# State space stage: its norm inside its preparation, group by group; relu and closing in the PSUM bank; projection ahead of the sums; norm lag of three groups

## The chip, the cores and the metric

The kernel runs on one core of a Trainium2 chip. The metric is the device time of one execution in microseconds. The core's engines work side by side and wait for one another by semaphores: TensorE (PE in the profile, its weight loads PEld), VectorE (DVE), ScalarE (ACT), GpSimd (POOL) and SyncE (SP), whose queue starts the transfers.

## What is computed

Two decoder layers over x, 16 sequences of 128 steps by 256 channels, in fp32. Six stages follow one another: attention, a recurrence (WKV), a ternary FFN, a selective state space, a long convolution, and experts. Each adds to x what it makes of the normalised x. The change touches the state space and the norms:

```python
def _layernorm(x, axis=-1, eps=1e-05):
    m = jnp.mean(x, axis=axis, keepdims=True)
    v = jnp.var(x, axis=axis, keepdims=True)
    return (x - m) / jnp.sqrt(v + eps)
...
            Bm = jnp.einsum('bld,dn->bln', hidden_states, WB)
            Cm = jnp.einsum('bld,dn->bln', hidden_states, WC)
            dt_w = dt_proj_weight @ dt_down.T
            dt = jnp.einsum('bld,ed->ble', hidden_states, dt_w)
            A = -jnp.exp(A_log)
            delta = jax.nn.softplus(dt + dt_proj_bias)
            def step(h, inp):
                delta_t, B_t, C_t, x_t = inp
                dA = jnp.exp(delta_t[..., None] * A)
                h = h * dA + (delta_t * x_t)[..., None] * B_t[:, None, :]
                y_t = jnp.einsum('bdn,bn->bd', h, C_t)
                return (h, y_t)
...
            out = jax.nn.relu(y @ out_proj_weight.T + out_proj_bias)
            out = out + D * hidden_states
```

## The kernel before, in words

x lies in SBUF with the time step on the partitions (`X`); the stages work on its transpose (`XT`), channels on the partitions, in two halves of 128 (`CH`). All work goes by four groups (`NG`) of four sequences (`GB`), 512 time steps a group (`GT`). Every stage is a block of instructions written out by hand for each engine; each engine takes its own in the order of the code, and a block ends with a barrier of all engines.

`stage_renorm` stands ahead of a stage: TensorE turns the stage before's result back (`norm_back`), VectorE adds it to X and takes mean and variance (lines 192 to 202), ScalarE the root, GpSimd (or VectorE, where other work is handed to GpSimd) writes the normalised `xn`, TensorE turns it into `norm_fore`, and ScalarE copies that to `XT`. On TensorE the forward turn of group g stands two groups behind the backward turn (`lag = 2`). Ahead of the state space nothing is turned back; SP's transfers of that stage's weights are issued in the same block.

`stage_s6` then has a block of preparation: the weights are turned and multiplied (`w_bank`), all eight time-step products go to two pairs of banks (`dt_bank`, line 1229), then the products for B and C (`bc_bank`, line 1235). ScalarE makes delta from them with Abs, Exp and Ln, two groups at a time (lines 1265 to 1275), VectorE adds the positive part (1292, 1299), GpSimd and at the end VectorE multiply by x (`times_x`, 1201).

The loop's block handles 64 units, 16 states for each group. In unit k TensorE spreads B's row k + 4 over the partitions (`spread_b` into `b_bank`, line 1355), then C's row k + 1 (`spread_c`, `c_bank`, 1363), and sums the states with the identity (`sum_states`, `y_bank`, 1371). ScalarE copies B's row to SBUF (`keep_b`, 1416), in odd units C's row too (`keep_c`, 1421), and makes the decay (`forget`, 1427). GpSimd makes u from B's row (`make_u`, 1458) and in odd units half of the product with C (`weigh`, 1468). VectorE runs the recurrence as a scan (line 1500) and multiplies by C (`hc`, 1509).

A group's sum is multiplied by the output weights while the next group runs: `project` (1380) writes to `b_bank`, the bank of B's rows, behind the sums of that group's states 3 and 5; ScalarE's relu (1411) frees the bank and writes `s_r`; VectorE's `finish` (1486), two instructions behind state 9, adds D times x from `XT` and `s_r`, both in SBUF. The last group's projection, relu and finish follow the loop.

## Time and profile before

| | |
|---|---|
| median of 3 runs | 1748.8 us (1746.48 to 1749.34) |
| profiled execution, its own time | 1749.64 us |
| its span in the profile | 1747.8 us |
| PE busy, mean granted clock | 1371.0 us, 0.89 |
| DVE, ACT, POOL busy | 996.1, 722.6, 761.0 us |

### The profile page before, as it was taken

The numbers are of one execution on the slowest core, as the hardware profiler recorded it, in microseconds if no ns is written. First come the engines' busy times: TensorE is split into PE (matmuls) and PEld (weight loads), VectorE is DVE, ScalarE is ACT, GpSimd is POOL, SyncE is SP. The second block draws the span as 40 slices with busy tenths as digits, with TensorE's granted clock in tenths as the row PEclk, the third lists the DMA queues.
The fourth block names the chain that finished last, engine by engine and source line by source line (L and its number), as shares of the span: only waits on it lengthen the run. The fifth ranks groups of instructions, "written<-read, shape, count | busy, mean of one in ns | idle before, by whom it ended". The sixth has DMA issues, their size and how long they took to land. (4 is left out here: it accounts for less than half of the span.)

```text
span 1747.8 us, 21310 instructions
## 1 busy us (share of the span) xinstructions
PE 1371.0 (78%) x6771; PEld 1050.7 (60%) x6772; DVE 996.1 (57%) x1473; ACT 722.6 (41%) x1568; POOL 761.0 (44%) x694
## 2 busy tenths in 40 slices
PE   3899999999997215016698888684269999999997
PEld 3788989888886112015233323374248888888886
DVE  5344444444444678785499889669743333333333
ACT  3344444444443435875666555232043333333221
POOL 2323332332310631461398777569534444434332
PEclk8999999999998557558799889887579999999999
DMA  6321021020000020000000000100110101010001
GB/s 184 82 49 33 17 49 49 0 48 0 0 0 1 0 87 0 0 0 14 0 1 1 0 1 1 49 1 1 50 49 1 49 1 49 1 49 0 0 0 48
DMA packets 38216, 42.17 MB, mean 24 GB/s; under 512 B 4880, under 2 KB 34496, under 8 KB 38016
## 3 DMA queue, kind: packets, MB, share of 16 engines
q1 hardware_dynamic: 38144, 41.30, 8.4%
q8 instruction: 34, 0.56, 0.1%
q14 instruction: 38, 0.31, 0.1%
HBM read 39.19 MB, written 2.10 MB: 24 GB/s over the span
## 5 line engine op out<-in xcount | busy, mean ns | idle before, releaser
L1945 POOL TENSOR_TENSOR moe_hidden_rest<-moe_hidden,moe_hidden_head 128x512 fp32r<-128x512 f32 x100 | 129.0, 1290 | 266.2 <-ACT moe_hidden_head L1916 266.2
L375 POOL TENSOR_TENSOR attn_probs<-attn_probs,attn_inverse_sums 128x512 f32<-128x512 f32 x64 | 66.6, 1041 | 352.3 <-DVE attn_inverse_sums L529 352.3
L1984 DVE TENSOR_TENSOR moe_scaled<-moe_silu,moe_value_bank 128x512 f32<-128x512 f32 x100 | 68.8, 688 | 261.4 <-PE moe_value_bank L1871 261.4
L1923 ACT ACTIVATE moe_silu<-moe_gate_bank 128x512 f32<-128x512 f32 x100 | 59.8, 598 | 297.6 <-PE moe_gate_bank L1871 297.6
L1458 POOL TENSOR_TENSOR s_u<-s_dx,s_b_rows 128x1024 f32<-128x1024 f32 x64 | 152.1, 2393 | 5.1 <-ACT s_b_rows L1416 5.1
L1500 DVE TENSOR_TENSOR_SCAN s_h<-s_decay,s_u 128x1024 f32<-128x1024 f32 x64 | 146.2, 2284 | 9.1 <-POOL s_u L1458 5.5
L1371 PE MATMUL s_y_bank<-s_hc,all_ident 128*128 128x512 f32 x256 | 139.6, 671 | 2.0 <-ACT s_y L1406 1.5
L573 ACT ACTIVATE attn_probs<-attn_s_bank,attn_neg_max 128x128 f32<-128x128 f32 x256 | 90.4, 365 | 66.9 <-DVE attn_neg_max L522 66.9
L546 ACT ACTIVATE attn_probs_turned<-attn_t_bank 128x512 f32<-128x512 f32 x64 | 38.2, 597 | 166.2 <-PE attn_t_bank L413 166.2
L515 DVE TENSOR_SCALAR attn_keys<-attn_k_bank,attn_bk 128x512 f32<-128x512 f32 x64 | 48.1, 751 | 73.2 <-PE attn_k_bank L394 73.2
L1427 ACT ACTIVATE s_decay<-s_delta,s_a 128x508 f32<-128x508 f32 x128 | 82.5, 683 | 0.0
L522 DVE TENSOR_REDUCE attn_neg_max<-attn_s_bank 128x4 f32<-128x512 f32 x64 | 44.3, 692 | 65.8 <-PE attn_s_bank L459 64.2
L1869 PE MATMUL moe_gate_bank<-moe_xh,moe_weight_head 128*128 128x512 f32 x200 | 78.5, 392 | 3.8 <-PEq L1723 2.0
L1371 PEld LDWEIGHTS s_y_bank<-s_hc,all_ident 128*128 128x128 f32 x256 | 46.8, 204 | 57.5 <-issue 53.4
L436 PE MATMUL attn_v_bank<-attn_weight_head,attn_xh 128*128 128x256 f32 x256 | 78.1, 305 | 3.3 <-PEq L69 3.3
L1869 PE MATMUL moe_y_bank<-moe_hidden_head,moe_weight_head 128*128 128x512 f32 x200 | 77.9, 389 | 0.8 <-POOL moe_hidden_rest L1945 0.8
L1869 PE MATMUL moe_value_bank<-moe_xh,moe_weight_head 128*128 128x512 f32 x200 | 78.3, 391 | 0.0
L1870 PE MATMUL moe_value_bank<-moe_xh,moe_weight_rest 128*128 128x512 f32 x200 | 78.3, 391 | 0.0
L1871 PE MATMUL moe_value_bank<-moe_xl,moe_weight_head 128*128 128x512 f32 x200 | 78.1, 391 | 0.0
L1870 PE MATMUL moe_gate_bank<-moe_xh,moe_weight_rest 128*128 128x512 f32 x200 | 78.1, 390 | 0.0
L1871 PE MATMUL moe_gate_bank<-moe_xl,moe_weight_head 128*128 128x512 f32 x200 | 78.1, 390 | 0.0
L1871 PE MATMUL moe_y_bank<-moe_hidden_rest,moe_weight_head 128*128 128x512 f32 x200 | 77.8, 389 | 0.0
(309 smaller groups left out, 4006.0 us busy)
## 6 DMA issues: line engine op xcount, KB each, us to landing
moe_raw<-in_moe_gate SPq DMA_DIRECT2D x5, 640.0 KB, 4.1
moe_raw<-in_moe_value SPq DMA_DIRECT2D x5, 640.0 KB, 5.2
moe_raw<-in_moe_down SPq DMA_DIRECT2D x5, 640.0 KB, 7.1
all_x<-in_x SPq DMA_DIRECT2D x4, 512.0 KB, 5.4
all_y<-in_ctx SPq DMA_DIRECT2D x1, 2048.0 KB, 12.3
attn_codes<-in_L_attn_wq_codes SPq DMA_DIRECT2D x8, 256.0 KB, 2.6
attn_scales<-in_L_attn_wq_scales SPq DMA_DIRECT2D x32, 64.0 KB, 3.2
attn_codes<-in_L_attn_wk_codes SPq DMA_DIRECT2D x8, 256.0 KB, 3.7
```

The source lines that it names most:

```text
L375: nc.gpsimd.tensor_tensor(PR[:, j, :, :], PR[:, j, :, :], RS[:, j, :].unsqueeze(2).to_broadcast([P, GB, T]), ALU.mult).then_inc(probs_made, 1)
L436: nc.tensor.matmul(v_bank[:, k * PW:(k + 1) * PW], XH[:, c, b, :], WH[:, w, 4 + c, :], start=c == 0, stop=False)
L573: last = nc.scalar.activation(PR[:, j, b, :], s_bank[:, b * T:(b + 1) * T], ACT.Exp, bias=NM[:, j, b:b + 1], accum_out=SM[:, j, b:b + 1])
L1371: last = nc.tensor.matmul(y_bank[:, c, :], ident[:, :], hc[:, k % 2, c, :], start=n == 0, stop=n == STATES - 1)
L1427: last = nc.scalar.activation(decay[k % 2][:, c, :].rearrange("p (b t) -> p b t", b=GB)[:, :, 1:T], delta[:, c, GB * g:GB * g + GB, 1:T], ...
L1458: nc.gpsimd.tensor_tensor(u[:, k % U_RING, :, :].rearrange("p c (b t) -> p c b t", b=GB), dx[:, :, GB * g:GB * g + GB, :], b_rows[:, k % R ...
L1500: nc.vector.tensor_tensor_scan(h[:, k % 2, :, :].rearrange("p c t -> p (c t)"), decay[k % 2][:, :, :].rearrange("p c t -> p (c t)"), u[:, ...
L1869: nc.tensor.matmul(out, a_head, b_head, start=first, stop=False)
L1870: nc.tensor.matmul(out, a_rest, b_head, start=False, stop=False)
L1871: return nc.tensor.matmul(out, a_head, b_rest, start=False, stop=last)
L1945: nc.gpsimd.tensor_tensor(HL[:, r, :], hidden[:, r, :], HH[:, r, :].bitcast(F32), ALU.subtract).then_inc(hl_made, 1)
L1984: nc.vector.tensor_tensor(scaled[:, r, :], silu[:, r, :], value_bank[r][:, :], ALU.mult).then_inc(scaled_made, 1)
```

## The change

The norm ahead of the state space leaves `stage_renorm` and is written into the preparation's block, so one block and its barrier go. Every engine's list there is written group by group: the weights' work comes first on TensorE (it waits for four of the eight transfers, now issued first), then turns, time steps and B and C products alternate over one pair of time-step banks. ScalarE loads one table that has both Exp and Ln. In the loop the relu writes its bank in place, and VectorE finishes each half at once from that bank, behind state 5 and behind state 9. `project` stands ahead of the sums of states 4 and 8, `spread_b` behind them and five units ahead; `hc` has three buffers. The last half is projected into `c_bank`. In `stage_renorm`, where a result is turned back, the forward turn stands three groups behind. The core of the diff:

```diff
-                lag = 2
+                lag = 3 if YT is not None else 2
...
-        before((ahead_sync,))
...
-            w_bank = [banks.enter_context(nc.psum_tensor(f"s6_w_bank{k}", [P, 512], F32)) for k in range(3)]
-            dt_bank = [banks.enter_context(nc.psum_tensor(f"s6_dt_bank{k}", [P, CH, GT], F32)) for k in range(2)]
...
+            w_bank = [banks.enter_context(nc.psum_tensor(f"s6_w_bank{k}", [P, 512], F32)) for k in range(2)]
+            dt_bank = banks.enter_context(nc.psum_tensor("s6_dt_bank", [P, CH, GT], F32))
+            fore = [banks.enter_context(nc.psum_tensor(f"s6_fore{k}", [P, GB, CH, T], F32)) for k in range(2)]
...
+                    wait(pe, x_kept, g - 1)
...
+                        pe.wait_ge(normed, GB * g + b + 1)
...
+                        wait(pe, sized, CH * (g - 1) + e + 1)
+                        wait(pe, cut, CH * (g - 1) + e + 1)
...
+                pe.wait_ge(w_in, 64)
...
-                pe.wait_ge(kept, 1)
+                pe.wait_ge(kept, 2)
...
-                    last = nc.tensor.matmul(w_bank[2][:, c * D:(c + 1) * D], XP[:, c * P:(c + 1) * P], DPT[:, :],
+                    last = nc.tensor.matmul(w_bank[0][:, c * D:(c + 1) * D], XP[:, c * P:(c + 1) * P], DPT[:, :],
...
+                turn_normed(0)
+                turn_normed(1)
                 pe.wait_ge(kept, 4)
-                for g in range(NG):
-                    wait(pe, sized, 2 * (g - 1))
-                    wait(pe, cut, 2 * (g - 1))
-                    for e in range(CH):
-                        for c in range(CH):
-                            last = nc.tensor.matmul(dt_bank[g % 2][:, e, :], WDT[:, c, e * P:(e + 1) * P],
-                                                    XT[:, c, GB * g:GB * g + GB, :], start=c == 0, stop=c == CH - 1)
-                    last.then_inc(dt_made, 1)
...
+                time_steps(0)
+                turn_normed(2)
+                time_steps(1)
+                turn_normed(3)
+                rows(0)
+                time_steps(2)
+                rows(1)
+                time_steps(3)
+                rows(2)
+                rows(3)
...
+                root(2)
...
+                root(3)
...
+                keep_x(0)
+                nc.scalar.preload_act_table_set("natural_log_exp_and_others")
+                act.wait_ge(p_in, 64)
...
+                keep_x(1)
+                size(0)
+                keep_x(2)
+                soften(0)
+                size(1)
+                keep_x(3)
+                soften(1)
+                keep_rows(0)
+                size(2)
+                soften(2)
+                keep_rows(1)
+                size(3)
+                soften(3)
+                keep_rows(2)
+                keep_rows(3)
...
+                dve.wait_ge(p_in, 64)
+                above_zero(0)
+                above_zero(1)
+                softplus_end(0)
+                softplus_end(1)
+                rest_of_rows(0)
+                above_zero(2)
+                rest_of_rows(1)
+                softplus_end(2)
+                above_zero(3)
+                softplus_end(3)
+                rest_of_rows(2)
+                rest_of_rows(3)
                 times_x(dve, nc.vector, NG - 1)
...
+                for b in range(NB):
+                    pool.wait_ge(inverted, 2 * (b // GB + 1))
+                    nc.gpsimd.tensor_scalar(xn[:, b, :], X[:, b, :], sd[:, b:b + 1], offset[:, b:b + 1],
+                                            ALU.mult, ALU.add).then_inc(normed, 1)
...
-        U_RING, ROWS, AHEAD = 4, 8, 4
+        U_RING, ROWS, AHEAD, H_RING = 4, 7, 5, 3
+        PROJECT = (4, 8)
...
+        h, hc = s.sb("h", [P, 2, CH, GT]), s.sb("hc", [P, H_RING, CH, GT])
...
-        PROJECT = (3, 5)
...
         def outs_before(k):
-            g, n = max(k, 0) // STATES, max(k, 0) % STATES
-            return CH * max(g - 1, 0) + (sum(n > m for m in PROJECT) if g else 0)
+            g, n = k // STATES, k % STATES
+            return CH * (g - 1) + sum(n >= m for m in PROJECT) if g else 0
+        def out_bank(g, e):
+            return c_bank if g == NG - 1 and e else b_bank
...
-                    wait(pe, o_kept, outs_before(now))
+                    wait(pe, added, outs)
...
-                    wait(pe, o_kept, CH * g + e)
+                    if out_bank(g, e) is b_bank:
+                        wait(pe, added, CH * g + e)
                     for c in range(CH):
-                        last = nc.tensor.matmul(b_bank[:, :], WOT[:, c, e * P:(e + 1) * P], y[:, c, :],
+                        last = nc.tensor.matmul(out_bank(g, e)[:, :], WOT[:, c, e * P:(e + 1) * P], y[:, c, :],
...
-                    if k + AHEAD < UNITS:
-                        spread_b(k + AHEAD, k)
                     if k + 1 < UNITS:
                         spread_c(k + 1)
+                    if g and n in PROJECT:
+                        project(g - 1, PROJECT.index(n), min(k + AHEAD, UNITS))
                     if n == 0:
                         wait(pe, y_kept, g)
                     sum_states(n, k)
-                    if g and n in PROJECT:
-                        project(g - 1, PROJECT.index(n), min(k + AHEAD + 1, UNITS))
+                    if k + AHEAD < UNITS:
+                        spread_b(k + AHEAD, outs_before(k))
...
-                    wait(act, added, g)
                     act.wait_ge(o_made, CH * g + e + 1)
-                    nc.scalar.activation(r[:, e, :], b_bank[:, :], ACT.Relu, bias=ob[:, e:e + 1]).then_inc(o_kept, 1)
+                    nc.scalar.activation(out_bank(g, e)[:, :], out_bank(g, e)[:, :], ACT.Relu,
+                                         bias=ob[:, e:e + 1]).then_inc(o_kept, 1)
...
+                keep_b(0)
                 act.wait_ge(cleared, 2)
                 forget(0)
-                for k in range(AHEAD):
+                for k in range(1, AHEAD):
...
+                    if g and n == 0:
+                        keep_y(g - 1)
                     if g and n - 1 in PROJECT:
                         relu(g - 1, PROJECT.index(n - 1))
-                    if k + AHEAD < UNITS:
-                        keep_b(k + AHEAD)
-                    if g and n == 0:
-                        keep_y(g - 1)
+                    if k and k - 1 + AHEAD < UNITS:
+                        keep_b(k - 1 + AHEAD)
...
-                def finish(g):
-                    dve.wait_ge(o_kept, CH * (g + 1))
+                def finish(g, e):
                     here = slice(g * GB, (g + 1) * GB)
-                    for c in range(CH):
-                        last = nc.vector.scalar_tensor_tensor(
-                            YT[:, c, here, :], XT[:, c, here, :], skip[:, c:c + 1],
-                            r[:, c, :].rearrange("p (b t) -> p b t", b=GB), ALU.mult, ALU.add)
-                    last.then_inc(added, 1)
+                    dve.wait_ge(o_kept, CH * g + e + 1)
+                    nc.vector.scalar_tensor_tensor(
+                        YT[:, e, here, :], XT[:, e, here, :], skip[:, e:e + 1],
+                        out_bank(g, e)[:, :].rearrange("p (b t) -> p b t", b=GB), ALU.mult, ALU.add).then_inc(added, 1)
...
-                    wait(dve, y_made, k - 1)
+                    wait(dve, y_made, k - H_RING + 1)
...
-                    if n == 9 and g:
-                        finish(g - 1)
-                finish(NG - 1)
+                    if g and n - 1 in PROJECT:
+                        finish(g - 1, PROJECT.index(n - 1))
+                for e in range(CH):
+                    finish(NG - 1, e)
```

`measure`, `invert`, `root` and `keep_x` do what lines 199 to 241 do; `size` is Abs, `soften` Exp and Ln of one group, `keep_rows` and `rest_of_rows` copy B's and C's rows.

TensorE around the first projection of a group, before (`s_b_bank` from `s_y` is the projection, `s_c_bank` C's row, `s_y_bank` the sums of one state):

```order
L1355 MATMUL s_b_bank<-s_bc_parts,s_eye 128x512
L1363 MATMUL s_c_bank<-s_bc_parts,s_eye 128x512
L1371 MATMUL s_y_bank<-s_hc,all_ident 128x512 x2
L1380 MATMUL s_b_bank<-s_y,s_out_proj_turned 128x512 x2
L1355 MATMUL s_b_bank<-s_bc_parts,s_eye 128x512
L1363 MATMUL s_c_bank<-s_bc_parts,s_eye 128x512
L1371 MATMUL s_y_bank<-s_hc,all_ident 128x512 x2
```

The same place in the changed kernel:

```order
L1445 MATMUL s_b_bank<-s_bc_parts,s_eye 128x512
L1453 MATMUL s_c_bank<-s_bc_parts,s_eye 128x512
L1471 MATMUL s_b_bank<-s_y,s_out_proj_turned 128x512 x2
L1461 MATMUL s_y_bank<-s_hc,all_ident 128x512 x2
L1445 MATMUL s_b_bank<-s_bc_parts,s_eye 128x512
L1453 MATMUL s_c_bank<-s_bc_parts,s_eye 128x512
L1461 MATMUL s_y_bank<-s_hc,all_ident 128x512 x2
```

The projection has moved from behind the sums of a state to ahead of them, and B's row comes behind the sums.

TensorE in norm and preparation, before (`norm_fore` are the forward turns, `s_w_bank` the weights and some of the B and C products):

```order
L181 MATMUL norm_fore<-all_ident,norm_xn 128x128 x32
L126 UNCONDITIONAL_BRANCH
L1204 UNCONDITIONAL_BRANCH
L1208 MATMUL s_w_bank<-all_ident,s_dt_proj 128x128 x2
L1210 MATMUL s_w_bank<-all_ident,s_x_proj_bc 128x32 x2
L1215 MATMUL s_w_bank<-all_ident,s_out_proj 128x128 x4
L1220 MATMUL s_w_bank<-s_dt_proj_turned,s_x_proj 128x256 x2
L1229 MATMUL s_dt_bank<-s_xt,s_dt_weight 128x512 x16
L1235 MATMUL s_bc_bank<-s_xt,s_bc_turned 32x512 x2
L1235 MATMUL s_w_bank<-s_xt,s_bc_turned 32x512 x2
L1235 MATMUL s_bc_bank<-s_xt,s_bc_turned 32x512 x2
L1235 MATMUL s_w_bank<-s_xt,s_bc_turned 32x512 x2
```

The same engine and place in the changed kernel:

```order
L1239 MATMUL s_w_bank<-all_ident,s_dt_proj 128x128 x2
L1241 MATMUL s_w_bank<-all_ident,s_x_proj_bc 128x32 x2
L1246 MATMUL s_w_bank<-all_ident,s_out_proj 128x128 x4
L1251 MATMUL s_w_bank<-s_dt_proj_turned,s_x_proj 128x256 x2
L1216 MATMUL s_fore<-all_ident,s_xn 128x128 x16
L1226 MATMUL s_dt_bank<-s_xt,s_dt_weight 128x512 x4
L1216 MATMUL s_fore<-all_ident,s_xn 128x128 x8
L1226 MATMUL s_dt_bank<-s_xt,s_dt_weight 128x512 x4
L1216 MATMUL s_fore<-all_ident,s_xn 128x128 x8
L1233 MATMUL s_w_bank<-s_xt,s_bc_turned 32x512 x2
L1226 MATMUL s_dt_bank<-s_xt,s_dt_weight 128x512 x4
L1233 MATMUL s_w_bank<-s_xt,s_bc_turned 32x512 x2
```

The weights' work has moved ahead of the turns, and the products begin behind two of the four groups' turns.

VectorE around the finish of a group, before (line 1500 is the scan, shown by its opcode):

```order
L1500 SCALAR_TENSOR_TENSOR s_h<-s_decay,s_u 128x1024
L1509 TENSOR_TENSOR s_hc<-s_h,s_c_bank 128x512
L1486 SCALAR_TENSOR_TENSOR all_y<-s_xt,s_skip,s_r 128x512 x2
L1500 SCALAR_TENSOR_TENSOR s_h<-s_decay,s_u 128x1024
L1509 TENSOR_TENSOR s_hc<-s_h,s_c_bank 128x1024
```

The first of the two in the changed kernel:

```order
L1590 SCALAR_TENSOR_TENSOR s_h<-s_decay,s_u 128x1024
L1599 TENSOR_TENSOR s_hc<-s_h,s_c_bank 128x512
L1577 SCALAR_TENSOR_TENSOR all_y<-s_xt,s_skip,s_b_bank 128x512
L1590 SCALAR_TENSOR_TENSOR s_h<-s_decay,s_u 128x1024
L1599 TENSOR_TENSOR s_hc<-s_h,s_c_bank 128x1024
```

One half is closed behind state 5, out of the bank; the other follows behind state 9.

## Rows read from the trace of the kernel before

**Rows 1.** Windows: us, busy PE, PEld, DVE, ACT, POOL, clock, DMA, GB/s.

```profile
811.80:864.70 52.90, 34.56 (x92) 16.72 (x92) 23.63 (x60) 27.00 (x37) 17.47 (x19) 0.78 0.05 11
864.70:1115.80 251.10, 207.30 (x416) 76.67 (x416) 216.54 (x138) 142.30 (x237) 191.69 (x96) 0.91 0.00 0
```

**Rows 2.** Groups by line, 700 to 1180 us: busy us, mean ns, idle before.

```profile
L1500 DVE TENSOR_TENSOR_SCAN s_h<-s_decay,s_u 128x1024 f32<-128x1024 f32 x64 | 146.2, 2284 | 9.1 <-POOL s_u L1458 5.5 <-ACT s_decay L1427 3.3
L1509 DVE TENSOR_TENSOR s_hc<-s_h,s_c_bank 128x1024 f32<-128x1024 f32 x64 | 61.1, 955 | 16.5 <-ACT s_c_rows L1421 12.3 <-PE s_c_bank L1363 2.4
L1427 ACT ACTIVATE s_decay<-s_delta,s_a 128x508 f32<-128x508 f32 x128 | 82.5, 683 | 0.0
```

**Rows 3.** VectorE in order of time (start us, us): a steady pair of states.

```profile
892.62 1.22 DVE L1509 TENSOR_TENSOR s_hc<-s_h,s_c_bank 128x1024 f32<-128x1024 f32 x1
898.99 1.22 DVE L1509 TENSOR_TENSOR s_hc<-s_h,s_c_bank 128x1024 f32<-128x1024 f32 x1
```

**Rows 4.** All engines in order of time, around the first projection.

```profile
937.33 1.88 PE L1380 MATMUL s_b_bank<-s_y,s_out_proj_turned 128*128 128x512 f32 x4
941.86 0.69 DVE L1509 TENSOR_TENSOR s_hc<-s_h,s_c_bank 128x512 f32<-128x512 f32 x1 [1.18 <-ACT s_c_rows L1421]
```

**Rows 5.** In order of time: VectorE's finish at line 1486, and what follows it.

```profile
957.03 4.02 DVE L1486 SCALAR_TENSOR_TENSOR all_y<-s_xt,s_skip,s_r 128x512 f32<-128x512 f32 x2
964.56 0.79 PE L1363 MATMUL s_c_bank<-s_bc_parts,s_eye 64*128 64x512 f32 x1 [4.56 <-DVE s_hc L1509]
965.28 3.78 PE L1371 MATMUL s_y_bank<-s_hc,all_ident 128*128 128x512 f32 x4
975.84 0.69 DVE L1509 TENSOR_TENSOR s_hc<-s_h,s_c_bank 128x512 f32<-128x512 f32 x1 [1.92 <-ACT s_c_rows L1421]
977.26 1.99 PE L1371 MATMUL s_y_bank<-s_hc,all_ident 128*128 128x512 f32 x4
```

**Rows 6.** Window of 4 us behind that finish, columns as in the first group.

```profile
964.00:968.00 4.00, 3.44 (x5) 1.46 (x5) 3.96 (x4) 1.78 (x3) 1.22 (x1) 0.50 0.00 0
```

**Rows 7.** In order of time: SP's queue, GpSimd and TensorE in the third norm.

```profile
813.08 0.47 SPq L1186 DMA_DIRECT2D s_out_proj<-n_L_attn_out_proj_weight  x1
815.71 8.87 POOL L149 TENSOR_SCALAR norm_xn<-all_x,norm_sd,norm_offset 128x256 f32<-128x256 f32 x16 [46.13 <-SPq L126]
817.92 1.97 PE L181 MATMUL norm_fore<-all_ident,norm_xn 128*128 128x128 f32 x8 [7.82 <-POOL norm_xn L149]
824.62 1.10 PE L181 MATMUL norm_fore<-all_ident,norm_xn 128*128 128x128 f32 x8 [0.30 <-POOL norm_xn L149]
```

**Rows 8.** The slowest transfer of the stage's weights: KB, us from issue to landing.

```profile
s_out_proj<-n_L_attn_out_proj_weight SPq DMA_DIRECT2D x1, 256.0 KB, 2.7
```

**Rows 9.** In order of time: the preparation, from its first to its last instruction.

```profile
827.72 0.66 PE L1208 MATMUL s_w_bank<-all_ident,s_dt_proj 128*128 128x128 f32 x2 [2.00 <-PEq L69]
832.17 16.74 PE L1229 MATMUL s_dt_bank<-s_xt,s_dt_weight 128*128 128x512 f32 x32 [0.69 <-ACT s_dt_weight L1249]
845.25 1.28 ACT L1275 ACT_TABLE_LOAD   x1
846.55 2.00 ACT L1275 ACTIVATE s_delta<-s_delta 128x1024 f32<-128x1024 f32 x2
862.50 1.94 DVE L1201 TENSOR_TENSOR s_dx<-s_delta,s_xt 128x1024 f32<-128x1024 f32 x1
```

**Rows 10.** Window of 4 us in the preparation, columns as in the first group.

```profile
836.00:840.00 4.00, 4.00 (x8) 1.70 (x8) 0.00 (x0) 1.26 (x2) 0.00 (x0) 0.78 0.00 0
```

**Rows 11.** In order of time: the last relu and the last finish.

```profile
1113.64 0.69 ACT L1411 ACTIVATE s_r<-s_b_bank,s_out_bias 128x512 f32<-128x512 f32 x1 [2.20 <-PE s_b_bank L1380]
1114.36 1.41 DVE L1486 SCALAR_TENSOR_TENSOR all_y<-s_xt,s_skip,s_r 128x512 f32<-128x512 f32 x2 [8.90 <-ACT s_r L1411]
```

**Rows 12.** In order of time: VectorE and GpSimd in the second norm.

```profile
576.22 1.22 DVE L192 TENSOR_TENSOR all_x<-all_x,norm_back 128x1024 f32<-128x1024 f32 x1 [2.79 <-PE norm_back L161]
579.65 4.30 POOL L149 TENSOR_SCALAR norm_xn<-all_x,norm_sd,norm_offset 128x256 f32<-128x256 f32 x8 [3.96 <-DVE norm_offset L209]
```

176 lines of the change are left out of this document (105 added, 71 removed).

## Prediction, made blind

> **What bounds the kernel now.** I read the busy times by stretch first. From the third norm's first instruction to the loop's first, 811.8 to 864.7 us, no engine is busy more than 35 of 52.9 us: this stretch is a chain of waits. From 864.7 to 1115.8 VectorE is busy 216.5 of 251.1 us [rows 1]: it bounds the loop, and what it waits for, or does besides scan and `hc`, is what can be had. In the steady state two units take 6.37 us, from one full `hc` to the next, with no wait between them [rows 3]. The groups by line then give VectorE's losses: 12.3 us before `hc` for C's rows copied by ScalarE, 2.4 for C's bank, and 3.3 before scans for the decay [rows 2].
>
> The order of time says why. The projection takes TensorE 1.88 us, the relu follows, and VectorE then waits 1.18 us for C's row: it was queued on TensorE behind B's row, which needed the bank that the relu frees. This is the first of six such waits [rows 4]. Behind state 9 the two finishes take 4.02 us; TensorE has nothing to sum and sits idle 4.56 us; the granted clock then stands at 0.50, four sums take 3.78 us where they take 1.99 later, and VectorE waits 1.92 us for C's row, the first of three such places [rows 5, 6].
>
> **The change, part by part.**
>
> *Loop.* The new place of `project` is ahead of the sums. Counted from the start of C's row k + 1, whose own matmul takes 0.43: projection 0.43 to 2.15 (four matmuls as in [rows 4]), sums to 3.87. ScalarE copies C's row, makes the decay (two instructions of 0.68 that overlap a little, [rows 2]) and is free at about 2.3; the relu, 0.69 us [rows 11], ends at 3.15. VectorE, which started its scan just ahead of zero, has `hc` done at 2.85 (2.28 and 0.69 by [rows 2, 4]), waits 0.35 for the relu, and finishes one half. Behind the finish on VectorE stands the next scan, which thus starts 0.35 late plus the finish; B's row k + 5 and C's row k + 2 on TensorE follow the finish at about 4.1 and are done by 5.1, ahead of the scan's end at 6.3, so nobody waits there. TensorE idles 0.2 us, not 4.56, so the clock should not fall.
>
> The finish itself: before, both tensor inputs came from SBUF, and in the loop, with GpSimd at work, one took 2.01 us on average, against 0.70 at the end with GpSimd idle [rows 5, 11]. Now one input is in PSUM. The row nearest to it is `hc` of 512 columns, SBUF times PSUM: 0.69 us while GpSimd multiplies beside it [rows 4]. Bounds are 0.69 and 2.01; I take 0.70. The relu that writes PSUM has no row; the relu to SBUF takes 0.69 [rows 11], and I take the same.
>
> So the loop gives back: waits 12.3 for C's rows, 2.1 of the 2.4 for C's bank and 3.0 of the 3.3 for the decay, which followed the others; three double finishes at 4.02, that is 12.1. It pays six times 0.70 + 0.35 = 6.3. Together 17.4 + 12.1 - 6.3 = **23.2 us**, less 0.3 for overlap at the borders: 22.9. The begin I cost at nothing: B's first row is copied ahead of the decay, but C's first row now stands behind five rows of B instead of four, which takes the gain back. Bounds: 15 (the waits for the clock stay, 8.5) and 25 (no wait for the relu). Three buffers of `hc` and B's rows five ahead cost nothing: in steady state TensorE's order is the same.
>
> *Tail.* The last half goes to `c_bank` without a wait for the relu, and each finish follows its own relu. Before, the second relu started at 1113.64 and the two finishes ended at 1115.8 [rows 11]. Now four matmuls follow at once: the relu starts at 1112.45, one finish follows it, end 1113.9: **1.9 us**.
>
> *Norm and preparation.* GpSimd normalises from 815.71, 0.55 us an item [rows 7]. TensorE's first wait is for the four weights' transfers, the fourth issued at 813.1 [rows 7]; with at most 2.7 us to landing [rows 8] it starts at 815.8. The weights' work took 3.8 us at the low clock, from 827.7 to 831.5 [rows 9], and now ends at 819.6. Two groups' turns at 1.97 [rows 7] end at 823.5, and the time steps begin there, not at 832.2. When does the clock rise? Before, it rose inside the window 836 to 840, some 10 us after TensorE began at 827.7 [rows 9, 10]; I take 825.7. Until then 2.6 of 32 time-step matmuls are done at 0.86 (a quarter of 3.78 less the last one's way out; 0.43 at the high clock, [rows 5]); the other 29.4, the turns of two groups (1.10 each, [rows 7]) and eight of the sixteen B and C matmuls at 0.43 end at 825.7 + 12.6 + 2.2 + 3.4 = 843.9. One dt pair instead of two should hold nobody: ScalarE's Abs and VectorE's cut of a half are done a turn or a B and C product before the half is needed again. Behind the last time step stand Abs 0.69 (as the relu), Exp and Ln 2.0 [rows 9], and on VectorE the sum 1.22 and two rests of 0.69 (as `hc` of both widths, [rows 3, 4]), and the product with x, which took 1.94 beside GpSimd [rows 9]; with the semaphores' hops 7.5 us. The block ends at 851.4 and the loop starts at 851.7 instead of 864.7: **13.0 us**. In it lie the barrier of the dropped block and four of five table loads of 1.28 us [rows 9]. Bounds: 9 (clock up only at 830, dt halves in lockstep) and 15.
>
> The page ScalarE: Activation LUTs of the Trainium skill, section What ACT_TABLE_LOAD costs, puts a switch at about 2.66 us with the drain. By it the four loads would be worth 10.6 us rather than 5.1 and the stretch up to 5 us more; the trace has the next Ln 0.02 us behind the load, so I leave it at the row.
>
> *Lag of three.* In the second norm VectorE waits 2.79 us for the fourth group turned back, because that turn stood behind the first forward turn on TensorE; GpSimd then waits 3.96 for VectorE [rows 12], more than 2.79, so the gain reaches the end: **2.8 us**. In the norms ahead of convolution and experts VectorE has no such wait (there it normalises itself, or waits for ScalarE's copy first): nothing, bounds -0.5 and +0.5.
>
> *Sum.* 22.9 + 1.9 + 13.0 + 2.8 = 40.6 us. The profiled execution took 1749.6, so 1709.0; the median of the runs is 0.8 lower: **1708 us**.
>
> **Rivals.**
>
> *The finish stays slow* at 2.01 us: 6 x 1.3 = 7.9 us less gain, 1716. For it: every finish beside GpSimd was slow. Against: `hc` and scan, each with one input in PSUM, keep 0.69 and 2.28 beside GpSimd. 8%.
>
> *The clock still falls once a group*: 8.5 us back, 1717. For it: a pause of TensorE sufficed at 957 to 964. Against: the new pause is 0.2 us. 8%.
>
> *The preparation gives half*: dt halves in lockstep and the clock late, 1714. There is a rule for this. In the trace before, turns alone did lift the clock: four groups' turns from 817.9 on, and the last took 1.10 instead of 1.97 [rows 7]. If all the same turns did not count and the clock rose only 5.9 us behind the first time step, as 838 lies behind 832.2 [rows 9, 10], the time steps would pay 1.8 us, 1710. The page TensorE: Matmul & The Clock Gate of the Trainium skill, Part 4: PE-mode transpose, says so of transposes ("it doesn't count as PE-busy the same way"); this trace disagrees by the 1.10. Both together 16%.
>
> *Slower than before*: the loop starts at the low clock (TensorE idles 4 us before it) and, with B's rows now behind the sums and the finish, never gets out. At 0.50 a unit takes six matmuls at 0.86, about 5.0 us, instead of 3.19: 64 x 1.8 = 115 us lost, 1823. It decides from 22 of 64 units on. Against: before, the loop left the low clock each time within 14 us. 2%.
>
> *The change does nothing measurable*: would need all four terms to fail. 1%.
>
> **How the numbers follow.** My own case, 65%, has 1702 to 1714. With the first three rivals the range is 1701 to 1720; it leaves out the slower case and the tails, some 12% in all. Within 0.2% (3.5 us, about what a measurement tells from no change) of 1748.8 lies 1%, slower 2%, faster 97%.
>
> **What would show it.** Right: the loop's first scan near 856 us, VectorE's finishes at 0.7 us, no window in the loop at 0.50 but the first, VectorE's idle time before `hc` under 4 us, TensorE's pause behind a finish under 1 us, one table load in the stage, no wait of VectorE for the fourth turn at 573 us. Wrong: finishes near 2 us, windows at 0.50 behind them, waits for the time-step bank's cut in the preparation.

## The result, and the profile after

The kernel after takes 1701.03 us (median of 4 runs, 1700.81 to 1701.47) where before took 1749.07 on the same chip: a ratio of 0.971 with an interval of 0.966 to 0.9761. The second comparison, behind the experiments, gave 1701.35 against 1748.06, a ratio of 0.9735 (0.9722 to 0.9749). So the gain is 46.7 to 48.0 us, and I had forecast 40.6. The sign was right, and most of the places; the size was too small by about a sixth. 0.971 times 1748.8 is 1698, below my range of 1701 to 1720. The median itself, 1701.03, stands at the range's lower end, and the first ratio rests on four executions of before, one of which took 1762.88; by the second ratio it would be 1702.5.

The two profiled executions differ by 49.2 us of span. Their stretches, each from one first instruction to the next (us), with the forecast:

| stretch | before | after | gain | forecast |
|---|---|---|---|---|
| to the second norm | 562.8 | 561.2 | 1.6 | 0 |
| second norm, to WKV's first product | 28.6 | 26.2 | 2.4 | 2.8 |
| WKV and FFN | 220.4 | 220.0 | 0.4 | 0 |
| third norm and preparation | 52.9 | 37.3 | 15.6 | 13.0 |
| loop's start to its first scan | 5.6 | 3.6 | 2.0 | with the next |
| first scan to last `hc` | 234.4 | 211.1 | 23.3 | 22.9 |
| last `hc` to the convolution's first copy | 43.5 | 39.8 | 3.7 | 1.9 |
| convolution and fifth norm | 124.3 | 124.1 | 0.2 | 0 |
| experts and end | 475.3 | 475.3 | 0.0 | 0 |

From its first scan to its last the kernel after takes 208.8 us; the experiments below are read by this number, too. Windows of the kernel after over the two stretches of [rows 1], same columns:

```profile
807.30:844.70 37.40, 28.98 (x92) 13.66 (x93) 24.42 (x60) 23.68 (x34) 15.70 (x19) 0.91 0.07 16
844.70:1068.60 223.90, 195.91 (x416) 73.02 (x416) 208.21 (x138) 141.85 (x236) 189.09 (x96) 0.98 0.00 1
```

VectorE is now busy 208.2 of the loop's 223.9 us, and the clock has gone from 0.91 to 0.98 there, from 0.78 to 0.91 in the preparation. The groups by line that answer to [rows 2], 844 to 1120 us:

```profile
L1590 DVE TENSOR_TENSOR_SCAN s_h<-s_decay,s_u 128x1024 f32<-128x1024 f32 x64 | 146.1, 2282 | 3.6 <-POOL s_u L1550 3.5
...
L1599 DVE TENSOR_TENSOR s_hc<-s_h,s_c_bank 128x1024 f32<-128x1024 f32 x64 | 61.1, 954 | 3.4 <-PE s_c_bank L1453 1.2
...
L1577 DVE SCALAR_TENSOR_TENSOR all_y<-s_xt,s_skip,s_b_bank 128x512 f32<-128x512 f32 x7 | 5.2, 747 | 7.6 <-ACT s_b_bank L1501 7.6
```

The work is the same (146.1 and 61.1 us) and the waits are gone: 3.6 and 3.4 us of idle time where there were 9.1 and 16.5. Around the first projection, all engines in order of time (compare [rows 4, 5]):

```profile
917.21 0.50 PE L1453 MATMUL s_c_bank<-s_bc_parts,s_eye 64*128 64x512 f32 x1 [0.62 <-DVE s_hc L1599]
...
917.64 1.98 PE L1471 MATMUL s_b_bank<-s_y,s_out_proj_turned 128*128 128x512 f32 x4
...
919.39 0.69 DVE L1599 TENSOR_TENSOR s_hc<-s_h,s_c_bank 128x512 f32<-128x512 f32 x1
...
919.66 0.66 ACT L1501 ACTIVATE s_b_bank<-s_b_bank,s_out_bias 128x512 f32<-128x512 f32 x1
...
920.36 0.75 DVE L1577 SCALAR_TENSOR_TENSOR all_y<-s_xt,s_skip,s_b_bank 128x512 f32<-128x512 f32 x1 [0.28 <-ACT s_b_bank L1501]
...
921.27 0.50 PE L1445 MATMUL s_b_bank<-s_bc_parts,s_eye 64*128 64x512 f32 x1
```

`hc` waits for nothing, a finish is 0.75 us behind a wait of 0.28, and TensorE goes on as soon as it is done. The preparation, TensorE, ScalarE and VectorE in order of time (compare [rows 7, 9]):

```profile
811.91 0.69 PE L1239 MATMUL s_w_bank<-all_ident,s_dt_proj 128*128 128x128 f32 x2 [6.26 <-DMA s_x_proj<-in_L_attn_x_proj_weight]
...
815.50 2.06 PE L1216 MATMUL s_fore<-all_ident,s_xn 128*128 128x128 f32 x16
817.89 3.67 PE L1226 MATMUL s_dt_bank<-s_xt,s_dt_weight 128*128 128x512 f32 x8 [0.34 <-ACT s_xt L1277]
...
837.61 3.62 PE L1233 MATMUL s_w_bank<-s_xt,s_bc_turned 128*32 128x512 f32 x8
844.72 0.46 PE L1445 MATMUL s_b_bank<-s_bc_parts,s_eye 64*128 64x512 f32 x1 [3.49 <-PEq L1181]
```

```profile
817.77 1.28 ACT L1314 ACT_TABLE_LOAD   x1
819.06 0.23 ACT L1316 ACTIVATE s_a<-s_a 128x32 f32<-128x32 f32 x1
```

```profile
843.18 1.22 DVE L1195 TENSOR_TENSOR s_dx<-s_delta,s_xt 128x1024 f32<-128x1024 f32 x1
```

Sixteen turns take 2.06 us, so they already run at 2.4 GHz. Windows of 2 us say when the clock rose (columns of [rows 1], the clock third from the end):

```profile
813.00:815.00 2.00, 2.00 (x7) 1.80 (x8) 1.97 (x8) 1.26 (x4) 1.89 (x4) 0.50 0.00 0
815.00:817.00 2.00, 2.00 (x15) 1.73 (x14) 1.28 (x9) 1.18 (x3) 1.89 (x5) 0.80 0.00 0
```

It rose at about 815.8, 4 us behind TensorE's first instruction; I had put 825.7. The trace of before had shown a second, sooner rise than the one I took: in the third norm's turns, which began at 817.92 [rows 7], 6 us behind their begin.

```profile
822.00:824.00 2.00, 1.68 (x8) 1.52 (x8) 0.00 (x0) 1.02 (x1) 2.00 (x4) 0.50 0.00 0
824.00:826.00 2.00, 1.43 (x11) 0.91 (x9) 0.00 (x0) 1.26 (x2) 0.57 (x2) 0.98 0.00 0
```

The table load ahead of the preparation's Exp (817.77 above) is the only one left. Of the five of before, four stood in the preparation and the fifth in the loop, ahead of its first decay:

```profile
864.72 1.28 ACT L1427 ACT_TABLE_LOAD   x1 [4.06 <-PEq L1191]
```

The loop's begin, VectorE, and two windows of 4 us:

```profile
848.35 2.29 DVE L1590 TENSOR_TENSOR_SCAN s_h<-s_decay,s_u 128x1024 f32<-128x1024 f32 x1 [3.49 <-POOL s_u L1550]
...
851.86 1.22 DVE L1599 TENSOR_TENSOR s_hc<-s_h,s_c_bank 128x1024 f32<-128x1024 f32 x1 [1.22 <-PE s_c_bank L1453]
```

```profile
848.70:852.70 4.00, 2.01 (x3) 0.79 (x3) 2.78 (x2) 2.23 (x5) 4.00 (x2) 0.50 0.00 0
...
856.70:860.70 4.00, 4.00 (x11) 1.55 (x10) 3.96 (x3) 2.19 (x4) 4.00 (x3) 0.99 0.00 0
```

The loop's tail and the second norm (compare [rows 11] and [rows 12]):

```profile
1067.78 0.75 DVE L1577 SCALAR_TENSOR_TENSOR all_y<-s_xt,s_skip,s_c_bank 128x512 f32<-128x512 f32 x1 [0.97 <-ACT s_c_bank L1501]
```

```profile
571.80 1.22 DVE L192 TENSOR_TENSOR all_x<-all_x,norm_back 128x1024 f32<-128x1024 f32 x1
```

The fourth group's add waits for nothing where it waited 2.79 us.

### The profile page after: what moved, and what is told of

Same layout as the page of the kernel before. It is cut to its first block and busy times, and to the rows that moved or that the text cites. A ratio compares the mean times of both kernels' runs of the same rounds, so it can differ in the third digit from the quotient of the medians.

```text
span 1698.6 us, 21276 instructions
## 1 busy us (share of the span) xinstructions
PE 1352.2 (80%) x6772; PEld 1040.4 (61%) x6772; DVE 989.8 (58%) x1473; ACT 718.9 (42%) x1564; POOL 757.8 (45%) x694
## 5 line engine op out<-in xcount | busy, mean ns | idle before, releaser
L1590 DVE TENSOR_TENSOR_SCAN s_h<-s_decay,s_u 128x1024 f32<-128x1024 f32 x64 | 146.1, 2282 | 3.6 <-POOL s_u L1550 3.5
L1461 PE MATMUL s_y_bank<-s_hc,all_ident 128*128 128x512 f32 x256 | 127.8, 622 | 0.5 <-DVE s_hc L1599 0.5
L1961 PE MATMUL moe_y_bank<-moe_hidden_head,moe_weight_rest 128*128 128x512 f32 x200 | 77.8, 389 | 0.0
```

The source lines that it names most:

```text
L1461: last = nc.tensor.matmul(y_bank[:, c, :], ident[:, :], hc[:, k % H_RING, c, :], start=n == 0, stop=n == STATES - 1)
L1590: nc.vector.tensor_tensor_scan(h[:, k % 2, :, :].rearrange("p c t -> p (c t)"), decay[k % 2][:, :, :].rearrange("p c t -> p (c t)"), u[:, ...
L1961: nc.tensor.matmul(out, a_rest, b_head, start=False, stop=False)
```

## The experiments

Each starts from the kernel after, except the last. Where an effect is small beside what moves from execution to execution, I read the stretch of the table above that the edit touches, not the whole time. In the profiled executions of the kernels with sums first, with finishes from SBUF at even places, and with the new begin, the convolution took 139 to 140 us instead of 124; their stretches ahead of it are undisturbed, and most of their timed executions are without it.

**Lag of two groups again.**

```diff
-                lag = 3 if YT is not None else 2
+                lag = 2
```

> The kernel after, with the lag back at two groups in every norm that adds. Theory: the lag's gain lies in two places, the second norm (VectorE's wait for the fourth turn, 2.5 us) and the begin of the convolution, where TensorE's clock after the change is back at full speed some 1.8 us sooner; both come back, so about 4.3 us over the kernel after, 1705.3. Rival, the forecast as it stood: only the wait in the second norm comes back, 2.5 us, 1703.5, and the 1.8 us at the convolution are the clock's own doing.

Measured 1705.43 (1703.76 to 1706.82), 4.1 to 4.4 more. But only one of the two places that I named is there: last `hc` to convolution takes 39.8 us as after, and the second norm takes 29.8 instead of 26.2, that is 3.6. GpSimd's wait is back:

```profile
578.51 4.30 POOL L149 TENSOR_SCALAR norm_xn<-all_x,norm_sd,norm_offset 128x256 f32<-128x256 f32 x8 [3.96 <-DVE norm_offset L209]
```

This wait is 1.08 us in the kernel after, so 2.9 us of the difference are the lag's own. The three profiles with a lag of two have 28.6, 29.7 and 29.8 us there, the eleven with a lag of three 26.1 to 27.2; both kinds spread by a microsecond, and the granted clock falls and rises at different points of the turns in them. The lag is worth 2.4 to 3.6 us by these pairs, all of it in the second norm; my theory of the 1.8 us ahead of the convolution fell.

**The loop of before.** `UNITS` to the end of the stage is the text of before; norm and preparation stay.

```diff
-        U_RING, ROWS, AHEAD, H_RING = 4, 7, 5, 3
-        PROJECT = (4, 8)
+        U_RING, ROWS, AHEAD = 4, 8, 4
+        PROJECT = (3, 5)
...
```

> The kernel after, with the whole loop of before (its order, its rings, relu to SBUF, both finishes behind state 9); norm and preparation stay as after. Theory: loop and tail are worth what the two traces show, 25.3 and 1.9 us, so 1701 + 27 = 1728. Rival 1, the forecast's terms: 22.9 + 1.9, 1726. Rival 2: some of the loop's gain is owed to the earlier, faster entry (the clock stands high at the first row in the new order), then the old loop gains from it too and this kernel stands at 1722 or below.

Measured 1730.18 (from 1729.17): 29 us, over both numbers. First scan to last takes 231.6 us, 22.8 more; last `hc` to convolution takes 43.5 as before. The begin takes 4.5 us where the same text took 5.6 in before. B's first row takes 0.76 us in both, so the clock doesn't explain it; the table load does, for here the preparation leaves the table that the decay needs (before: the load at 864.72, above, and the decay at 866.01, 1.25 us behind the loop's first product; here 0.17):

```profile
846.03 1.29 ACT L1513 ACTIVATE s_decay<-s_delta,s_a 128x508 f32<-128x508 f32 x2 [3.05 <-DVE s_decay L1578]
```

The wait for C's rows is back almost whole, by VectorE's waits:

```profile
DVE s_hc L1595 <- ACT s_c_rows L1507: 10.5, 8, 2.0
```

So the 1.8 us ahead of the convolution belong to what the loop leaves behind, not to the lag.

**The finish from SBUF.**

```diff
-                    nc.scalar.activation(out_bank(g, e)[:, :], out_bank(g, e)[:, :], ACT.Relu,
+                    nc.scalar.activation(r[:, e, :], out_bank(g, e)[:, :], ACT.Relu,
...
-                        out_bank(g, e)[:, :].rearrange("p (b t) -> p b t", b=GB), ALU.mult, ALU.add).then_inc(added, 1)
+                        r[:, e, :].rearrange("p (b t) -> p b t", b=GB), ALU.mult, ALU.add).then_inc(added, 1)
```

> The kernel after, but the relu writes a tile in SBUF and VectorE's finish reads it there; places and waits as after. Theory: a finish with two inputs in SBUF shares its port with GpSimd and takes 2.0 us instead of 0.75; six in the loop, 6 x 1.25 = 7.5 us more, 1708.5. Rival: the finish was slow before only because two stood together behind a long weigh of GpSimd; then it keeps 0.75 and the time stays at 1701. A second question: TensorE then pauses about 2 us behind each finish; if a pause of that size already lowers its clock, windows at 0.50 appear and the time passes 1712.

Measured 1704.08 (from 1702.37), and the loop from first scan to last 209.7 us, 0.9 more. A finish takes 0.88 us, not 2.0, so the theory as put is wrong: two inputs in SBUF are not slow wherever GpSimd works. GpSimd and VectorE at the first one:

```profile
921.68 1.27 POOL L1560 TENSOR_TENSOR s_hc<-s_h,s_c_rows 128x512 f32<-128x512 f32 x1 [0.47 <-DVE s_h L1590]
...
922.62 0.88 DVE L1577 SCALAR_TENSOR_TENSOR all_y<-s_xt,s_skip,s_r 128x512 f32<-128x512 f32 x1 [0.30 <-ACT s_r L1501]
```

It ends at 923.50, 0.55 us behind the end of GpSimd's half `hc` (922.95). GpSimd pays too, which I had not looked for: its next product starts while the finish is under way and takes 2.82 us, where the others take 2.35, all six times. The timeline shows it joined with the one behind it (two take 4.67 elsewhere):

```profile
922.91 5.14 POOL L1550 TENSOR_TENSOR s_u<-s_dx,s_b_rows 128x1024 f32<-128x1024 f32 x2
```

**The projection behind the sums.**

```diff
-                    if g and n in PROJECT:
-                        project(g - 1, PROJECT.index(n), min(k + AHEAD, UNITS))
                     if n == 0:
                         wait(pe, y_kept, g)
                     sum_states(n, k)
+                    if g and n in PROJECT:
+                        project(g - 1, PROJECT.index(n), min(k + AHEAD, UNITS))
```

> The kernel after with the projection behind the sums of its state, as before; everything else as after. Theory: the projection ends 1.7 us later, so VectorE waits about 2.0 us for the relu instead of 0.28, six times: about 10 us more, 1711, with no wait for C's row since the rows go first. Rival: the relu's lateness is hidden (the decays come ahead of it on ScalarE anyway) and B's row makes up for it, 1701 to 1703; then the new place of the projection is worth nothing by itself.

Measured 1713.21 (from 1712.8), 12 us more, first scan to last 220.3 us, 11.5 more. VectorE's waits, TensorE behind one finish, and a window of 4 us:

```profile
DVE all_y L1577 <- ACT s_b_bank L1501: 11.9, 6, 2.0
```

```profile
995.58 0.47 PE L1445 MATMUL s_b_bank<-s_bc_parts,s_eye 64*128 64x512 f32 x1 [1.62 <-DVE all_y L1577]
```

```profile
1000.00:1004.00 4.00, 4.00 (x6) 1.46 (x6) 3.81 (x3) 1.93 (x4) 2.83 (x2) 0.50 0.00 0
```

The six waits are the 2.0 us foretold: 10.3 of the 11.5 us. TensorE pauses 1.6 us around each finish, and behind one of the six the clock did fall (from 997.4 to 1004.2 us). So the place of `project` is worth 10 us, and the clock was lost once where the kernel after keeps it.

**C's first row ahead.**

```diff
-                for k in range(AHEAD):
-                    spread_b(k, 0)
+                spread_b(0, 0)
                 spread_c(0)
+                for k in range(1, AHEAD):
+                    spread_b(k, 0)
```

> The kernel after, but at the loop's begin TensorE makes C's first row behind the first of B's rows and not behind all five. Theory: VectorE's first hc no longer waits 1.22 us for C's bank, and the loop ends 1.2 us sooner, 1699.8. Rival: B's third row, which GpSimd needs at 850.6, slips by a matmul of 0.79 and a copy and makes GpSimd late instead; then nothing is gained, 1701.

Nothing gained: 1703.07 (from 1700.67), first scan to last 208.6 us. The wait for C's bank is gone and one of the same length has come, by VectorE's waits:

```profile
DVE s_h L1591 <- ACT s_decay L1519: 1.3, 1, 1.3
```

The second decay stands on ScalarE behind all five copies of B's rows. The rival named the wrong engine, but the rule was right: the next in the queue is as late.

**Extra turns ahead of the weights' work**, and **the weights' work behind the first turns.**

```diff
+                for _ in range(17):
+                    nc.tensor.transpose(fore[0][:, 0, 0, :], ident[:, :], ident[:, :])
                 pe.wait_ge(w_in, 64)
```

```diff
+                turn_normed(0)
+                turn_normed(1)
                 pe.wait_ge(w_in, 64)
...
-                turn_normed(0)
-                turn_normed(1)
                 pe.wait_ge(kept, 4)
```

(In the second, ScalarE's copies of those two groups and all its roots move ahead with them.)

> The kernel after, with 17 extra turns of the identity (thrown away) on TensorE ahead of the weights' work, while TensorE waits for their transfers from 807.4 to 811.9. Theory: the clock rises some 4 us after TensorE begins, whatever it does; it then rises at about 811.9, and the weights' work takes 1.8 us instead of 3.6: 1.8 us less, 1699.3. Rival 1: turns alone don't lift the clock; it rises at 815.9 as before, 1701. Rival 2: the rise has its own beat and may come anywhere, so 1699 to 1703.

> The kernel after, but TensorE turns groups 0 and 1 first (paced by GpSimd's 0.55 us an item) and does the weights' turns and products behind them. Theory, an early start is all that lifts the clock: it still rises near 816, the weights' work then runs at the high clock, and the time steps start about 1.5 us later than 817.9: 1702.5. Rival, the forecast of the preparation (rise some 10 us behind TensorE's begin): rise at 822, 3 to 4 us more, 1705. Rival 2: only the dense work on the weights lifts it, rise behind 820 as well; the window rows tell whether it rose in the turns or in the weights' work.

Measured 1702.3 (1701.87 to 1702.72) and 1706.15 (from 1705.32); the preparation takes 37.0 and 39.1 us (after: 37.3, and 37.5 in its second profile). Windows of 2 us of the one with extra turns, then its first instruction on TensorE:

```profile
811.00:813.00 2.00, 0.86 (x6) 0.66 (x7) 1.93 (x11) 0.45 (x2) 1.04 (x2) 1.00 0.43 92
813.00:815.00 2.00, 2.00 (x8) 1.43 (x7) 1.93 (x10) 1.13 (x4) 1.89 (x5) 0.64 0.03 8
815.00:817.00 2.00, 2.00 (x10) 1.87 (x9) 1.86 (x12) 0.78 (x2) 1.89 (x4) 0.50 0.00 0
817.00:819.00 2.00, 1.70 (x11) 1.20 (x10) 0.11 (x1) 1.90 (x2) 2.00 (x5) 1.00 0.00 0
```

```profile
808.07 2.05 PE L1238 MATMUL s_fore<-all_ident 128*128 128x128 f32 x17 [1.71 <-PEq L69]
```

Here the clock was still high from the stage before, fell at about 813.6 while TensorE was busy again, and rose at 817. And the kernel with the weights late, TensorE and the window of its rise:

```profile
813.31 4.32 PE L1216 MATMUL s_fore<-all_ident,s_xn 128*128 128x128 f32 x16 [6.21 <-POOL s_xn L1404]
```

```profile
817.00:819.00 2.00, 1.67 (x12) 1.04 (x10) 0.76 (x5) 2.00 (x4) 1.89 (x5) 0.98 0.00 0
```

It rose at 817, 3.8 us behind TensorE's begin, and all that TensorE had done by then were turns. So turns alone lift the clock, a second time beside [rows 7], and the forecast's 10 us is not a property of the stage. In all eleven profiles that have the new preparation without the extra turns the rise came 3.8 to 4.5 us behind TensorE's first instruction there. The extra turns brought nothing, since the clock fell behind them: rival 2, with the size near zero.

**The finish from SBUF, projections one state earlier**, so that it meets `make_u`; beside the third experiment's edit:

```diff
-        PROJECT = (4, 8)
+        PROJECT = (3, 7)
```

> The finish reads the relu from SBUF, as in the third experiment, and the two projections stand at states 3 and 7 instead of 4 and 8, so that each finish comes behind a full hc, where GpSimd is inside make_u (two inputs in SBUF) and not in the half hc. Theory: two engines with two SBUF inputs each share the port; a finish then takes 2 to 2.8 us as the second one did before, 6 x 1.5 = 9 us more, 1710 or later. Rival: the 2.8 us of before came from two finishes in a row; single ones keep 0.88 everywhere, 1702. TensorE's pause behind a finish of 2.8 us would be over 3 us, which also tells whether such a pause lowers its clock.

Measured 1714.55 (from 1712.27); first scan to last 217.8 us, 9.0 more, as the theory had it. GpSimd and VectorE in order of time:

```profile
916.11 4.66 POOL L1550 TENSOR_TENSOR s_u<-s_dx,s_b_rows 128x1024 f32<-128x1024 f32 x2
```

```profile
918.97 2.35 DVE L1577 SCALAR_TENSOR_TENSOR all_y<-s_xt,s_skip,s_r 128x512 f32<-128x512 f32 x1
```

The finish starts inside the second of two `make_u` and ends at 921.3, again 0.55 behind the end of that one (920.77); GpSimd's own two take 4.66 as ever. So VectorE was held until GpSimd was through. The same reading explains 4.02 us in [rows 5]: the first finish started inside GpSimd's half `hc` and took 1.26 us, the second started 0.5 us into the next `make_u` and took 2.83; both end 0.55 behind GpSimd's end, and the two `make_u` there take 2.79 instead of 2.35. The mean of 2.01 that the prediction went by belongs to neither finish. The page SBUF — State Buffer of the Trainium skill, "Who interferes with whom", states it: a VectorE instruction with two inputs in SBUF contends with a GpSimd one that reads SBUF. This pair of experiments agrees (0.88 and 2.38 us by place alone). TensorE's pause around these finishes is 1.5 to 1.6 us, not over 3, and the clock fell behind one of the six here too.

**Even places, finish from PSUM.** Only `PROJECT = (3, 7)`.

> The kernel after with its two projections at states 3 and 7 instead of 4 and 8, finish from PSUM as after: the finish then stands beside GpSimd's make_u, where the one from SBUF took 2.38 us. Theory: a finish with one input in PSUM keeps 0.75 there, and the time stays at that of the kernel after, within 1 us (the relu is waited for less or more by what ScalarE does then). Rival: whatever its inputs, a finish beside make_u is slow, 2.4 us, and the time goes 8 us up.

Measured 1701.81 (1701.39 to 1702.79). VectorE beside a running `make_u`:

```profile
917.27 0.75 DVE L1577 SCALAR_TENSOR_TENSOR all_y<-s_xt,s_skip,s_b_bank 128x512 f32<-128x512 f32 x1
```

0.75 us: the input in PSUM is what frees the finish of GpSimd. Its relu is no longer waited for either, and first scan to last is 207.7 us, 1.1 less than after. The microsecond is lost again: last `hc` to convolution takes 42.1 us instead of 39.8, because the clock stands at 0.50 until the convolution's first products are under way. From the last forward turn's end to the first copy it takes 5.7 us here as in before, 3.9 after, where the clock is back at 1.00 almost from the start of it. Loop tail and lag are those of the kernel after, so of the 3.7 us gained there 1.9 are the tail's and 1.8 are how the clock falls and rises around the norm.

**Another begin of the loop.** In place of the first u on GpSimd, VectorE's own; the last group's product with x in the loop; C's row behind B's first; the second decay behind B's third.

```diff
-                times_x(dve, nc.vector, NG - 1)
...
+                nc.vector.tensor_tensor(dx[:, :, last_x, :], delta[:, :, last_x, :], XT[:, :, last_x, :],
+                                        ALU.mult).then_inc(dx_made, 1)
+                dve.wait_ge(b_kept, 1)
+                nc.vector.tensor_tensor(
+                    u[:, 0, :, :].rearrange("p c (b t) -> p c b t", b=GB), dx[:, :, 0:GB, :],
...
+                keep_b(1)
+                keep_b(2)
+                forget(1)
```

> A try at a faster version, the kernel after with another begin of the loop: the product with x of the last group (needed from state 48 on) moves from the end of the preparation into the loop, where VectorE idles 3.5 us for the first u; VectorE makes that first u itself (one product of 1.22 us where GpSimd takes 2.35); C's first row goes behind B's first; and ScalarE makes the second decay ahead of B's last two rows, which the fifth experiment showed to be needed with it. Theory: 1.2 us for the product, 1.1 for the u and 1.2 for C's row, 3.5 us less than the kernel after. Rival: VectorE's two products meet GpSimd's make_u and take 2.4 us each, and all that is left is 1 us.

> The kernel after itself, on the same chip as the two others, as their measure, and to see how far its own stretches repeat: theory, the start of the second norm, of the loop and of the convolution move by up to 2 us against one another with TensorE's clock, and the loop from first to last scan repeats within 0.3 us (208.8). No change is expected against 1701, or as this chip runs, 48 us below before.

The kernel after gave 1701.35 (1700.38 to 1704.13) and this one 1699.34 (from 1698.39), 2.0 us less, with ratios to before of 0.9722 (0.9709 to 0.9735) and 0.9735 (0.9722 to 0.9749): the intervals overlap, so the whole time alone does not show it. The stretches do: from the third norm to the last `hc` 248.8 us, against 252.1 and 252.2 in the two profiles of the kernel after, 3.3 less of the 3.5 expected. VectorE in order of time:

```profile
847.59 1.23 DVE L1595 TENSOR_TENSOR s_u<-s_dx,s_b_rows 128x1024 f32<-128x1024 f32 x1
848.92 2.29 DVE L1608 TENSOR_TENSOR_SCAN s_h<-s_decay,s_u 128x1024 f32<-128x1024 f32 x1
```

Its product takes 1.23 us, since GpSimd's first starts at 849.3 only. The first scan follows the loop's start by 2.8 us instead of 3.6. The kernel after itself repeated its loop from scan to scan within 0.1 us (208.8, 208.7) and its other stretches up to the loop within 2.1.

**The loop alone, on the kernel before.** The text of after from `UNITS` on, with the norm, preparation and lag of before.

```diff
-        U_RING, ROWS, AHEAD = 4, 8, 4
+        U_RING, ROWS, AHEAD, H_RING = 4, 7, 5, 3
...
```

> The other half of the change undone: norm, preparation and lag as before, with the loop of after. Theory, the parts add: the loop gives its 25 to 27 us and the tail here too, and what is missing against the kernel after is the preparation's 15.6 and the lag's 2.5 to 3.6: 1701.2 + 18.6 = 1720. The loop's first scan follows the loop's start by 3.6 to 3.9 us as in all kernels with its new begin, and first scan to last takes 208.8. Rival: part of the loop's gain needs TensorE's clock high at entry; after the old preparation it stands low for the first states, then the loop is 1 to 2 us longer and the time 1722.

Measured 1721.52 (1717.39 to 1722.79); before on this chip 1746.69. That is 20.2 more than the kernel after, where 18.6 were foretold. The preparation takes 52.9 us as before, the second norm 29.7, the begin 4.0, first scan to last 210.1 us, 1.4 more than after. The rival's place is seen, VectorE at the loop's begin:

```profile
872.86 1.22 DVE L1513 TENSOR_TENSOR s_hc<-s_h,s_c_bank 128x1024 f32<-128x1024 f32 x1 [2.53 <-PE s_c_bank L1367]
```

C's first row is 2.53 us late and not 1.22. But the rival's reason, the clock, is not it. The kernel with a lag of two has the clock low from its first row on as well (0.76 us), and yet the wait is that of the kernel after, and first scan to last takes 208.7 us:

```profile
849.65 0.76 PE L1445 MATMUL s_b_bank<-s_bc_parts,s_eye 64*128 64x512 f32 x1 [3.49 <-PEq L1181]
857.08 1.22 DVE L1599 TENSOR_TENSOR s_hc<-s_h,s_c_bank 128x1024 f32<-128x1024 f32 x1 [1.21 <-PE s_c_bank L1453]
```

What differs is on ScalarE. Behind the old preparation the loop's first decay needs a table load, and the new order has put B's first copy ahead of it, so the load now delays the copies of B's later rows, and C's row stands behind those on TensorE:

```profile
865.42 1.28 ACT L1432 ACT_TABLE_LOAD   x1
```

So 1.8 us (1.4 and 0.4 of the begin) the loop gets only behind the new preparation. By the traces the load's 1.28 us is most of it (no run moved the load alone); the clock is 0.3 us of the begin: B's first row took 0.46 us in the two profiles of the kernel after, whose begin is 3.6 us, and 0.76 in the eight others with this preparation and this begin, where it is 3.9.

## Why the prediction was right, and where it fell short

**Right in mechanism and size.** *Waits for C's rows, for its bank and for the decay*: 17.4 us foretold; VectorE's idle time before scan and `hc` fell by 18.6 us, from 25.6 to 7.0, and 2.0 of that lie before the first scan, in the begin, which leaves 16.6. *Projection ahead of the sums, finish from PSUM*: 6.3 us foretold for six finishes with their waits; measured 6 x 0.75 and 1.7 of wait, 6.2. The price of 0.70 was right for a reason that I had only half: the PSUM input matters beside a GpSimd instruction that is under way, and a finish from SBUF at the new places would have cost 0.88, with 0.47 more on GpSimd. *Clock in the loop*: no window at 0.50 but at the begin, as said. First scan to last `hc` gave 23.3 where the loop as a whole was to give 22.9. *Tail*: the last two finishes end 8.4 us behind the last `hc` instead of 10.3, the 1.9 foretold. *Lag*: 2.8 foretold, 2.4 in the two traces, 3.6 in the experiment, 2.9 by GpSimd's wait alone.

**The step that failed**: "I take 825.7" for the rise of the clock in the preparation. It was one row of before, 10 us from TensorE's begin to the rise, made into a rule, though the same trace had a rise 6 us behind the begin of the third norm's turns. The kernel after rose after 4 us, the one with the weights late after 3.8. From TensorE's begin to the last time step I had 28.1 us and the trace has 25.8: 2.3 us. TensorE began 0.5 us later than I said (the transfers), and behind the last time step it went 0.8 us faster, since the product with x found GpSimd idle and took 1.22 us, where I had left it at the 1.94 of [rows 9]. Together these are the 2.6 us that the stretch gave beyond the forecast. The clock's step is the largest single one, but it is 2.3 of the 8.6 us between the profiles' gain and the forecast; the rest lies in terms that I had left out.

**Terms that I did not have.** *The loop's begin*, costed at nothing: it gave 2.0 us. The prediction put all four dropped table loads into the preparation; one of them stood in the loop. From 5.6 us of before, the old begin behind the new preparation takes 4.5 (no load), the new begin behind it 3.9 (B's first row copied ahead of the decay), and 3.6 where the clock was still high at the first row; the new begin behind the old preparation takes 4.0. *The way into the convolution*: 1.8 us, from the clock; I had looked for the change in the norm's waits and not in what TensorE's work costs there. Preparation 2.6, begin and loop 2.4, convolution 1.8, what moved outside the change in this pair of profiles (1.6 and 0.4) and 0.2 in the convolution, less 0.4 at the lag, are the 8.6 us between 49.2 and 40.6.

The rivals: *the finish stays slow* is refuted for PSUM and has its condition shown. *The clock still falls once a group* did not happen in the kernel after, whose pauses behind the finishes are under 0.3 us; at pauses of 1.6 us the clock fell behind two of twelve, and at 4.56 us behind each of three, so it was a nearer thing than I had it. *Slower than before* did not come: the loop left the low clock 12 us behind its first product. *The preparation gives half* and *turns do not count* are refuted. All rivals that I priced lay on the side of a smaller gain; the range had no case for a clock that rises sooner than in the one row that I took. Even the upper bounds of my two large terms, 25 for the loop and 15 for the preparation, reach only 1704 together; measured were 25.3 and 15.6.

What stays open: why the clock rose 4 us behind TensorE's begin in one place and 6 and 10 in others, and why it fell at 813.6 in the kernel with extra turns. Nor is it shown what the parts of the preparation are worth, each by itself: no run keeps the old block, the old table loads or the old order alone. The same holds for the third buffer of `hc` and B's fifth row ahead.

## What to carry to other kernels

Read a resource that two engines share by place, not by mean: here a VectorE instruction with both inputs in SBUF costs 0.88 or 2.38 us by what GpSimd has under way when it starts, and can cost GpSimd 0.47 in its turn; with one input in PSUM it took 0.75 at both places. Put the work that a late engine waits for first in TensorE's queue (the projection ahead of sums that nobody waits for: 10 us). Count a table load in the block where it stands, and ask what stands behind it there: the 1.28 us in the loop's begin belonged to the preparation's choice of tables. And where a stretch hangs on TensorE's clock, give its cost two ends, not one: the earliest and the latest rise that the trace shows (6 and 10 us here), and room below, for the changed kernel rose at 4.

## What the runs showed of the hardware beyond that

The convolution's stretch has two lengths, 124 and 139 to 140 us, with the same instructions. Groups by line in it, of the kernel after and of the kernel with another begin:

```profile
L1708 DVE TENSOR_TENSOR conv_weighed<-conv_kv,conv_xt 128x448 f32<-128x448 f32 (+4 forms) x40 | 37.9, 1077 | 3.2 <-ACT conv_kv L1694 3.2
```

```profile
L1726 DVE TENSOR_TENSOR conv_weighed<-conv_kv,conv_xt 128x448 f32<-128x448 f32 (+4 forms) x40 | 54.3, 1488 | 3.2 <-ACT conv_kv L1712 3.2
```

Both engines multiply from SBUF there, and one of VectorE's products took 10.9 us (1.9 at most in the kernel after). That they shut one another out, as in the loop, fits but was not tried.

TensorE's clock rose 3.8 to 4.5 us behind the begin of its work in the new preparation (eleven profiles), 6 us behind the begin of the third norm's turns in before and 10 us behind that of the old preparation. Pauses of 1.6 us were followed by a fall in two of twelve cases.
